# A graph layer on one core: the self loop moves into the link matrix, and two waits move

## What was changed

Three edits. The self loop is counted into the link matrix: the identity is added to the diagonal square of `links`, and `sums_start`, which added dinv times `acc` to `x_kept` block by block, is gone, with its semaphore. The wait for x plus bias (`s_xb`) stands ahead of the results instead of in block 1 of the dense stage. In the message loop's start, the gathers of `h` for tiles 2 and 3 are issued ahead of GpSimd's wait for the stored inverse counts, and the store itself goes out from SyncE's queue instead of ScalarE's.

```diff
 # SyncE, ahead of the loop over relations
+            sp.wait_ge(s_inv, 1)
+            for lo, hi in PARTS:
+                sp.dma_start(inv_dram...[lo:hi, :, :], inv[lo:hi, :, :]).then_inc(s_invst, 16)
             with sp.Fori(1, R) as r:
                 load_relation(r)
 # GpSimd
             def pair(j):
                 for u in range(2):
                     t = 2 * j + u
-                    pool.wait_ge(s_T, t + 1)
-                    gather_h(t + 2, u)
                     if t >= 2:
+                        pool.wait_ge(s_T, t + 1)
+                        gather_h(t + 2, u)
 ...
             add_root(HELD + 1)
+            for u in range(2):
+                pool.wait_ge(s_T, u + 1)
+                gather_h(u + 2, u)
             pool.wait_ge(s_invst, 32)
 # ScalarE
             tile_hi(0, 0)
-            act.wait_ge(s_inv, 1)
-            for lo, hi in PARTS:
-                act.dma_start(inv_dram...[lo:hi, :, :], inv[lo:hi, :, :]).then_inc(s_invst, 16)
             act.wait_ge(s_deg, 1)
 # VectorE
-            def sums_start(b):
-                dve.wait_ge(s_xw, b + 1)
-                V.scalar_tensor_tensor(x_kept[:, b, :], acc[:, slot_of(b), :], dinv[:, b:b + 1], x_kept[:, b, :],
-                                       ALU.mult, ALU.add).then_inc(s_self, 1)
             def node_links(b):
 ...
-                last.then_inc(s_links, 1)
+                last.then_inc(s_diff, 1)
+                dve.wait_ge(s_diff, b + 1)
+                V.tensor_tensor(links[:, b, :], links[:, b, :], ident[0:ND, 0:ND], ALU.add).then_inc(s_links, 1)
 ...
                 for j in todo[:len(todo) // 2]:
                     grain(j, j % 2)
-                if b == 1:
-                    dve.wait_ge(s_xb, 16 * NB)
-                if b:
-                    sums_start(b - 1)
                 if b + 1 < NB:
                     gcn_lo(b + 1)
 ...
             node_links(1)
-            dve.wait_ge(s_self, NB - 1)
-            for b in range(NB - 1):
+            for b in range(NB):
                 xw_rest(b)
-            sums_start(NB - 1)
-            dve.wait_ge(s_self, NB)
-            xw_rest(NB - 1)
+            dve.wait_ge(s_xb, 16 * NB)
             for b in range(NB):
                 result(b)
```

More of the change, by code:

```diff
@@ L279, in relational_gnn_kernel @@
         s_snap0 = sem("first_snapshot_zero")
+        s_diff = sem("links_counted")
         s_links, s_linked = sem("links_ready"), sem("links_product")
@@ L285, in relational_gnn_kernel @@
         s_fin, s_out = sem("out_ready"), sem("out_stored")
-        s_self = sem("start_sums_ready")
         prep = ctx.enter_context(ExitStack())
@@ L430, in _ @@
                          zeros[:, :].unsqueeze(1).broadcast_to((P, KC, P))).then_inc(s_spare, 16)
+            sp.wait_ge(s_inv, 1)
+            for lo, hi in PARTS:
+                sp.dma_start(inv_dram.rearrange("(b d r) o -> d b (r o)", b=NB, r=R)[lo:hi, :, :],
+                              inv[lo:hi, :, :]).then_inc(s_invst, 16)
             with sp.Fori(1, R) as r:
@@ L708, in _ @@
             tile_hi(0, 0)
-            act.wait_ge(s_inv, 1)
-            for lo, hi in PARTS:
-                act.dma_start(inv_dram.rearrange("(b d r) o -> d b (r o)", b=NB, r=R)[lo:hi, :, :],
-                              inv[lo:hi, :, :]).then_inc(s_invst, 16)
             act.wait_ge(s_deg, 1)
```

## The program it belongs to

```python
h = relu(layernorm(x))
agg = segment_sum(h[src], edge_type * n + dst);  cnt = ...   # per (relation, node)
mean = agg / max(cnt, 1)
h1 = einsum('rni,rio->no', mean, W_rel) + h @ W_root + b_rgcn
xw = h1 @ W_gcn
deg = segment_sum(1, dst) + 1;  dinv = rsqrt(deg)
out = segment_sum(xw[src] * (dinv[src] * dinv[dst])[:, None], dst)
out = out + xw * (dinv * dinv)[:, None]      # the self loop
return x + out + b_gcn
```

## Baseline

| what | value |
|---|---|
| median of three runs | 1694.87 us |
| the profiled execution: its time, its span | 1688.22 us, 1686.4 us |
| busy share of the span: TensorE, VectorE, GpSimd, ScalarE | 88%, 62%, 47%, 35% |
| mean granted clock of TensorE, share of full | 0.961 |
| TensorE busy from 1460 to 1494 us | 0.00 us |
| TensorE busy from 1600 to 1682 us (82 us) | 81.85 us |

### One profiled run, no edit

The page is one execution under the profiler, slowest core; times in us unless marked ns, Lnnn a source line. Parts: engine busy times, 40 slices in busy tenths (PEclk is TensorE's granted clock), DMA queues, the critical chain, the costliest instruction groups (busy, mean ns, idle before and its releaser), DMA issues.

```text
span 1686.4 us, 33557 instructions
## 1 busy us (share of the span) xinstructions
PE 1477.6 (88%) x9030; PEld 1376.0 (82%) x9031; DVE 1053.6 (62%) x2494; ACT 585.7 (35%) x753; POOL 793.7 (47%) x577
## 2 busy tenths in 40 slices
PE   0798869999999999999999999999999993348898
PEld 0467659999998999999999999999999991348898
DVE  9999847667676776777767755555655552023632
ACT  7468422323223234433344334224224221012310
POOL 0211345656566556565665667767766760310000
PEclk9999989999999999999999999999999995769999
DMA  7521257777667777778777887788888873730011
GB/s 215 160 46 37 66 171 208 189 193 188 177 180 216 211 189 194 190 200 230 203 196 186 224 228 206 225 228 217 231 228 213 228 171 83 154 57 1 19 37 37
DMA packets 94278, 279.53 MB, mean 166 GB/s; under 512 B 19604, under 2 KB 21515, under 8 KB 94235
## 3 DMA queue, kind: packets, MB, share of 16 engines
q0 software_dynamic: 54336, 169.83, 43.2%
q1 hardware_dynamic: 37080, 105.17, 19.1%
q10 hardware_dynamic: 2819, 4.01, 0.8%
HBM read 212.97 MB, written 69.79 MB: 168 GB/s over the span
## 4 chain that ended last, share of the span: by engine, by line
PE 43%; DVE 21%; DMA 15%; issue 11%; POOL 5%; DVEq 2%; ACT 1%; POOLq 0%; ACTq 0%
DMA node_sums<-y_out,sum_row 12%; PE psY L1379 8%; PE psY L1381 7%; PE psY L1380 7%; PE psT L1366 6%; DVE w_ring L824 4%; PE psY L1486 2%; PE psY L1489 2%; PE psY L1487 2%; DVE h_gathered L1081 2%; PE psT L1396 2%; POOL invbuf L491 1%; PE psY L1308 1%; DVE oh_hi L990 1%; DVE oh_c L998 1%
## 5 line engine op out<-in xcount | busy, mean ns | idle before, releaser
L1379 PE MATMUL psY<-w_ring,a_hi 128*128 x1632 | 575.6, 353 | 0.0
L1381 PE MATMUL psY<-w_ring,a_lo 128*128 x1632 | 548.1, 336 | 0.0
L1380 PE MATMUL psY<-w_ring,a_hi 128*128 x1632 | 547.2, 335 | 0.0
L496 POOL DMA_INDIRECT node_sums<-y_out,sum_row x136 | 239.9, 1764 | 191.8 <-DVE sum_row L1100 106.6
L1379 PEld LDWEIGHTS psY<-w_ring,a_hi 128*128 128x128 f32 x1632 | 309.5, 190 | 1.9
L1380 PEld LDWEIGHTS psY<-w_ring,a_hi 128*128 128x128 f32 x1632 | 307.9, 189 | 0.0
L1381 PEld LDWEIGHTS psY<-w_ring,a_lo 128*128 128x128 f32 x1632 | 306.7, 188 | 0.0
L684 ACT ACTIVATE y_out<-psY,invbuf 128x768 f32<-128x768 f32 x136 | 122.8, 903 | 454.7 <-PE psY L1381 281.8
L483 POOL DMA_INDIRECT h_gathered<-h_rows,idx_src x138 | 170.7, 1237 | 179.9 <-PE psT L1366 140.3
L1116 DVE TENSOR_TENSOR a_lo<-psT,a_hi 128x768 fp32r<-128x768 f32 x137 | 131.0, 956 | 169.2 <-ACT a_hi L668 162.9
L1366 PE MATMUL psT<-same_dst,h_gathered 128*128 128x128 f32 x1644 | 212.4, 280 | 19.8 <-DVE same_dst L1086 14.8
(11 more groups left out here) (245 smaller groups left out, 1878.8 us busy)
## 6 DMA issues: line engine op xcount, KB each, us to landing
w_raw<-in_L_gnn_W_rel_dram SPq DMA_DIRECT2D x34, 2304.0 KB
node_sums<-in_L_gnn_b_rgcn_dram SPq DMA_DIRECT2D x1, 3750.0 KB
x_nodes<-in_x_dram SPq DMA_DIRECT2D x5, 672.0 KB
h_rows<-h_gathered ACTq DMA_DIRECT2D x10, 336.0 KB
x_kept<-in_x_dram SPq DMA_DIRECT2D x1, 3360.0 KB
out_dram<-x_kept SPq DMA_DIRECT2D x10, 336.0 KB
acc<-node_sums SPq DMA_DIRECT2D x4, 672.0 KB
w_root<-in_L_gnn_W_root_dram SPq DMA_DIRECT2D x1, 2304.0 KB, 8.4
```

What stands on the lines that cost most here:

```text
L496: nc.gpsimd.indirect_dma_start(sum_dram, bass.IndirectOffsetOnAxis(sum_row[u][:, 0:1], 0), ysb[u][:, :], None, compute_op=ALU.add).then_in ...
L1379: mm(o, ahi[u][:, c, :], part[0][:, c, cols], start=(c == 0), stop=False)
L1380: mm(o, ahi[u][:, c, :], part[1][:, c, cols], start=False, stop=False)
L1381: last = mm(o, alo[u][:, c, :], part[0][:, c, cols], start=False, stop=(c == KC - 1))
```

## Expected

TensorE was taken to set the pace wherever it is fed, with the change acting at two places where it is starved. 10 + 48.5 + 2 + 2 + 1 = 63.5 us, so 1694.9 - 63.5 = 1631 us, range 1622 to 1641 us.

## Timing with the edit

The kernel now needs 3.5% less time.

| | before | after |
|---|---|---|
| median | 1695.19 us (1693.49 to 1695.98, 4 runs) | 1635.81 us (1630.59 to 1638.79, 4 runs) |
| the profiled execution: time, span | 1688.22 us, 1686.4 us | 1638.79 us, 1637.0 us |

The ratio is 0.9648 (95% interval 0.9622 to 0.9673), that is 59.7 us less (55.4 to 64.1). The profiled execution of before is shorter than any of its four timed runs and that of after is the longest of its four, so the two spans differ by 49.4 us only.

What follows compares the result with a forecast made beforehand.

Steps and rivals of the forecast that it cites:

- the wait: Dense stage, VectorE's wait for x plus bias: without it a_lo follows a_hi about 1 us after TensorE stopped, 48.5 us back.
- TensorE's cold restart: Dense stage, behind the removed wait: TensorE need not restart at a low clock, some 2 us more.
- the start sums themselves bring little: Dense stage: a_lo would still await a_hi without the start sums; 0.3 us a block, 2 us in all.
- the end of the stage: Before the links product: last start sum gone, about 1.7 us earlier, two small identity additions in; 1 us net.
- the first term: Message loop's start: gathers ahead of the wait, store earlier, VectorE's weight split follows ScalarE at 230.5 instead of 241.00; 10 us.
- The way to a slower kernel: Links products, 107 us: TensorE unrested gets half its clock, adding about 100 us, ending near 1731 us; slower 0.02.

## Afterwards

### Why the prediction was right, and where a term was wrong

The forecast was 1631 us, a gain of 63.5: 10 at the start of the message loop and 53.5 in the dense stage. Measured are 1635.81 us and 59.4 by the medians.

The main cause is the moved wait. Before the change VectorE, which runs in order, stood 53.88 us at the wait for x plus bias in block 1 of the dense stage, while the tile operations behind it needed neither x nor the bias, and TensorE stood 49.5 us with it. With that wait alone put back into the changed kernel, and nothing else, the median went from 1635.81 to 1686.37 us. Forecast were 48.5 us for the wait and 2 us for TensorE's cold restart, 50.5 together; the run shows 50.6. That they agree to a tenth is luck, as its six timings range over 10 us; but in the traces too the wait is 48.6 us and the slow step behind it 2.7 to 2.8. In that run the granted clock stood at 0.54 during the idle stretch, at 0.67 in the 12 us in which the work began again and at 1.00 after. The Trainium skill, "TensorE: Matmul & The Clock Gate", in its Part 1, says that the clock is 1.2 GHz when TensorE is idle or cold and 2.4 GHz warm; the rows of this case agree.

That the start sums themselves bring little was right as well. The trace before showed nine of them from 1440 to 1575 us at 1.02 us each, and ahead of them, beside the one long wait, 43.0 us of waits for ScalarE, which looks like a cost:

```profile
L1190 DVE SCALAR_TENSOR_TENSOR x_kept<-acc,dinv,x_kept 125x768 f32<-125x768 f32 x9 | 9.2, 1018 | 96.9 <-DMA x_kept<-in_L_gnn_b_gcn_dram,zero_row 53.9 <-ACT acc L727 43.0
```

But the next instruction waits for `a_hi`, which ScalarE makes right behind the same evacuation, so VectorE would have waited anyway. With that work and those waits put back, without the wait for the bias, one execution took 1643.35 us; in its trace the blocks went from 8.67 to 8.92 us apart and the stage grew by 2.9 us. Forecast were 0.3 us a block, and 3 us with the end of the stage. The identity additions cost 0.29 us each, and only two of the ten lie ahead of the links products.

The step that failed is the size of the first term, 10 us at the start of the message loop. It took for granted that the gathered rows arrive soon after the gathers go out, so that ScalarE's weight split, ending at 230.5, would be the next to release VectorE. The gathers of tile 2 went out 12.8 us earlier, but the rows came only 5.5 us earlier: before the change the second gather had gone out while the DMA engines stood idle and taken 4.50 us; now it was under way for 11.85 us, beside the 2304 KB of weights on SyncE's queue, the root block and the other gathers in GpSimd's own. The weights landed 2 us later too. The kernel before with the start of the loop alone changed took 1691.63 us, by the ratio 5.3 less than without (1.7 to 8.6), by the medians 3.0. The changed kernel with the old start took 1641.81 us, 6.0 more than with the new. So this term is worth 3 to 6 us. With the gathers put ahead of the last root block the second took 8.3 us, so part of the delay is the place behind that block; how the rest divides between the weights and the other transfers was not tried. Even then the `a_lo` of that tile came only 2.3 us earlier, as the weights and the root block landed later, and with the root block the inverse counts that ScalarE needs: a transfer moved forward pushed others back. The Trainium skill, "DMA: Bandwidth & Descriptors", section "Queues, rings and completion order", says that each DMA engine goes round robin between the queues that have work for it. That fits a gather slowed by SyncE's weight load in another queue, and weights slowed by the gathers; no run here isolates it.

The way to a slower kernel was TensorE at half its clock through the links products for want of a rest, about 100 us. It did not come: in the changed kernel's trace the granted clock was 1.00 from 1540 to 1632 us. What did come, and is in no term, is a low clock over the first microseconds of these products, 0.81 over 16 us after the change and 0.89 over 15 us before, behind 4.6 and 5.6 us in which TensorE waited for VectorE. It is not due to the change. Where the mean clock of the 17 us from 1 us behind the first `xw_lo` was 0.90, the stretch from that `xw_lo` to the end took 112.8 us, with 0.84 it took 113.8 and with 0.82 it took 114.2 to 114.3; the trace of the kernel with the old dense stage and the new start is one of the last.

### What to carry to other kernels

On an engine that runs in order, a wait belongs right ahead of the first instruction that needs its data; look for the engine's longest single wait and ask which of the instructions behind it really need what it waits for. A long total of short waits, by contrast, can be free: check what the next instruction would have waited for. And when a gather is moved forward, cost it by what is in flight at its new place, not by its time while the DMA engines are idle.

### What the runs showed of the hardware that was not expected

The message loop's length scatters by several us from execution to execution, by more than the start of it gains. In four traces of kernels with the same message loop, all with the new start, the first `a_lo` of the dense stage came at 1426.4, 1428.8, 1431.8 and 1434.1 us; in the two with the old start it came at 1428.9 and 1436.3. The kernel with the start alone changed ran between 1681.38 and 1693.77 us in twelve runs, and so many were needed for its gain of some 5 us to stand out.

The links products began at a low granted clock in all seven traces, 0.50 to 0.55 in the 4 us from the first `xw_lo`, after TensorE had waited 4.6 to 6.3 us. How long it stayed low differs between executions, and this accounts for nearly all of the 1.5 us by which the last stretch differs.
